# First score tiles of dense and latent keys as one product, latent keys half a head ahead, and a split wait in the output tiles

## Chip, cores and metric

The kernel runs on one core of a Trainium2 chip. The metric is the time of one execution in microseconds on the device; several runs are summed up by their median. The engines are called by the names of the profile: PE (TensorE), PEld (its weight loads), DVE (VectorE), ACT (ScalarE), POOL (GpSimd) and SP (SyncE), whose queue issues the DMAs.

## What is computed

One transformer layer in fp32 on x of 1024 rows and 512 columns. The attention has 32 query heads of 128 columns, and each query is used twice: against dense keys and values that four heads share (8 groups of four heads), and against latent keys and values that each head has for itself. The two softmaxes are separate.

```python
x = hidden_states                       # 1 x 1024 x 512, after layer norm
q, k, v = x @ w_q, x @ w_k, x @ w_v     # 32 heads of q; 8 of k and v
lq = x @ w_lq                           # 128 columns
lk, lv = lq @ w_lk, x @ w_lv            # 32 heads each
q, k, lk = rope(q), rope(k), rope(lk)   # t * cos + rotate_half(t) * sin
attn = causal_attn(q, repeat(k, 4), repeat(v, 4), 1 / sqrt(128))
lat = causal_attn(q, lk, lv, 1 / sqrt(128))
x = x + attn @ w_o + lat @ w_lo
x = x + ffn(layernorm(x))               # dense product, router over 8 experts, LoRA
```

## The kernel before

**Numbers.** Every fp32 product is made as three matmuls in fp32r, each operand being split into a high and a low part: high by low, low by high, high by high (lines 514, 515 and 516, in the helper `mm3`). The high part is a copy on ACT (line 815, `X_hi`), the low part a subtraction, on DVE for the probabilities (line 1113, `PT_lo`) and on POOL for weights, keys, queries and outputs (line 1363, `X_lo`).

**Windows, slots and pieces.** The 32 heads run one after the other. A head has four windows, called w0 to w3 here: dense keys for query rows 0 to 511 and 512 to 1023, then latent keys for the same. A window has 4, 8, 4 and 8 slots, one for each block of 128 keys. In a slot PE does, in this order: the score tiles of the *next* window that the table TILE_SLOTS puts here (w3 makes those of the next head's w0), one "piece", the transposes of the probabilities of the block two ahead (line 587, into `bankT`), and the PV product of this block (into `bankO`). A piece is a part of a projection or of the output product: LK (half of the latent keys, n = 0 or 1), LV, Q, K, V, VT, and OUT0 or OUT1 (one output tile of 128 rows, whose first half is OT by Wo for the dense kind and whose second half is OT by Wlo for the latent kind). `pieces_of` gives the slot of each. A score tile is t = 0 to 3 of its window, of 128 to 512 columns in w0 and w2 and of 640 to 1024 in w1 and w3. Two score banks alternate; one of the two banks for pieces is half of the second score bank, so a piece's output is named `bankX` or `scores` in the trace.

**The other engines.** DVE takes a tile's row maximum and masks it (line 1107, `probs` and `nmax`), ACT exponentiates it in place (line 876), PE transposes it, ACT and DVE split the transposed block into `PT_hi` and `PT_lo`, PE multiplies. DVE also adds an output tile to `acc` (line 1140, from `bankX` or `scores`), scales a finished window's output by the inverse of its sums (line 1182, `o_raw`), and takes the low part of the output of some windows (line 1190, `OT_lo`). A rotary embedding goes: piece on PE, copy to `rot` on ACT, two half products with the sine on DVE (lines 1123 and 1124, `rot_half`), product with the cosine and sum on POOL (lines 1369 and 1371), high part on ACT, low part on POOL. `PTD` is the last, diagonal block of a window.

**Order.** Every engine has a queue written by hand, and semaphores stand between them: `row_maxed`, `exped`, `transposed`, `pt_lo`, `rope_lo` (a rotated tensor's low part is there), `x_ready` and `x_free` (a piece is made, its bank is free), `o_lo` and `w_lo` (low parts of outputs and weights). Weights come through `stage`, two slots that alternate: the load number n waits until the low part of n - 2 is made. `loads_of` gives the order of a head's loads. The chain of the engines repeats in the first three heads of a group; the fourth makes the next group's K and V besides. FIRST and FINAL are the first and the last head of all.

## Time and profile before

| what | us |
|---|---|
| median of 3 runs (lowest, highest) | 2037.39 (2037.15, 2038.4) |
| profiled execution | 2036.75 |
| its span in the profile | 2035.0 |
| PE busy in the span | 2018.2 (99%) |
| DVE busy | 1457.1 (72%) |
| ACT busy | 1203.7 (59%) |
| POOL busy | 889.9 (44%) |

The mean granted clock of PE was 0.998 of full speed. Busy times are sums of instructions, and PE's matmuls overlap one another, so an instruction's own duration is longer than its share of PE's time; that share is read from the starts of two neighbours. A row of the trace has the start in us from the span's start, the duration in us, engine, line, operation, output and inputs by the program's names, their shapes, and in brackets, where the engine was idle before, for how long and what released it.

### The profile page before, as it was taken

Reading aid. Unit: us, or ns where it says so; the run is one execution under the profiler, and the core shown is the slowest. Engines: PE = TensorE matmul, PEld = TensorE weight load, DVE = VectorE, ACT = ScalarE, POOL = GpSimd, SP = SyncE. Lnnn points to the kernel's source line nnn. Section 1 sums busy time; section 2 is a strip of 40 time slices with the busy share of each in tenths; the row PEclk is TensorE's granted clock in tenths of the full one; section 3 lists DMA queues with packets and bytes.
Section 4 is the critical chain, followed back from the end, with each engine's and each line's share of the span. In section 5 each row is a group of like instructions: output and inputs, shape, how many; then the busy total and the mean of one; then the engine's idle time right before and its main releaser. Section 6 shows DMA issues by size and latency. Waiting matters only on the chain.

```text
span 2035.0 us, 33416 instructions
## 1 busy us (share of the span) xinstructions
PE 2018.2 (99%) x11716; PEld 1753.1 (86%) x11716; DVE 1457.1 (72%) x2884; ACT 1203.7 (59%) x2505; POOL 889.9 (44%) x684
## 2 busy tenths in 40 slices
PE   8999999999999999999999999999999999999989
PEld 7888888888888888888888888888888888888877
DVE  7677776776777767777677776777776776777777
ACT  4666556565565656666566565666566565565651
POOL 5444544444443454444534454444544444443422
PEclk9999999999999999999999999999999999999999
DMA  3111111111111111112111111111111111111031
GB/s 108 47 34 44 48 28 38 34 49 37 38 39 39 33 44 37 44 28 49 33 44 37 39 39 28 49 34 44 48 28 41 32 49 39 37 39 38 23 68 42
DMA packets 101797, 83.78 MB, mean 41 GB/s; under 512 B 28152, under 2 KB 73848, under 8 KB 101632
## 3 DMA queue, kind: packets, MB, share of 16 engines
q1 hardware_dynamic: 101632, 81.65, 15.7%
q8 instruction: 95, 1.56, 0.3%
q14 instruction: 70, 0.57, 0.1%
...
## 4 chain that ended last, share of the span: by engine, by line
PE 97%; DVE 2%; ACT 1%; POOL 0%; issue 0%; DMA 0%; DVEq 0%; ACTq 0%
PE bankT L587 13%; PE scores L514 12%; PE scores L516 12%; PE scores L515 12%; PE bankX L514 9%; PE bankX L516 9%; PE bankX L515 9%; PE bankO L516 7%; PE bankO L515 7%; PE bankO L514 7%; PE scores L707 0%; PE scores L553 0%; DVE rot_half L1124 0%; DVE xnT_lo L1097 0%; ACT probs L876 0%
## 5 line engine op out<-in xcount | busy, mean ns | idle before, releaser
L815 ACT ACTIVATE PT_hi<-bankT 128x512 fp32r<-128x512 f32 (+2 forms) x640 | 337.5, 533 | 310.7 <-PE bankO L516 275.5
L1113 DVE TENSOR_TENSOR PT_lo<-bankT,PT_hi 128x512 fp32r<-128x512 f32 (+2 forms) x640 | 388.1, 607 | 175.7 <-ACT PT_hi L815 173.1
L876 ACT ACTIVATE probs<-probs,nmax 128x128 f32<-128x128 f32 (+7 forms) x512 | 393.9, 771 | 129.8 <-DVE nmax L1107 129.7
L1107 DVE CUSTOM_DVE_ANT_0 probs<-scores,mask 128x128 f32<-128x128 f32 (+7 forms) x512 | 379.2, 750 | 69.3 <-PE scores L516 68.0
L587 PE MATMUL bankT<-ident,probs 128*128 128x128 f32 x2304 | 382.7, 275 | 6.8 <-ACT probs L876 5.0
L587 PEld LDWEIGHTS bankT<-ident,probs 128*128 128x128 f32 x2304 | 279.6, 140 | 67.9 <-DVE PT_lo L1113 11.7
L1369 POOL TENSOR_TENSOR rot<-rot,cos 128x512 f32<-128x512 f32 x144 | 186.9, 1298 | 256.6 <-DVE rot_half L1124 256.6
L1363 POOL TENSOR_TENSOR OT_lo<-o_raw,OT_hi 128x512 fp32r<-128x512 f32 x63 | 98.3, 1560 | 319.9 <-ACT OT_hi L815 319.9
L815 ACT ACTIVATE OT_hi<-o_raw 128x512 fp32r<-128x512 f32 x128 | 146.7, 1146 | 139.7 <-DVE o_raw L1182 139.7
L1371 POOL TENSOR_TENSOR rot<-rot,rot_half 128x512 f32<-128x512 f32 x144 | 199.9, 1388 | 11.3
L1123 DVE TENSOR_TENSOR rot_half<-rot,sin 64x512 f32<-64x512 f32 x144 | 99.5, 691 | 135.3 <-ACT rot L815 132.3
L815 ACT ACTIVATE rot<-bankX 128x512 f32<-128x512 f32 x140 | 82.9, 592 | 101.9 <-PE bankX L516 101.9
L1124 DVE TENSOR_TENSOR rot_half<-rot,sin 64x512 f32<-64x512 f32 x144 | 140.6, 976 | 2.0
L514 PE MATMUL scores<-LKT_hi,QT_lo 128*128 128x384 f32 (+5 forms) x384 | 138.7, 361 | 0.2 <-POOL LKT_lo L1363 0.2
L1363 POOL TENSOR_TENSOR QT_lo<-rot,QT_hi 128x512 fp32r<-128x512 f32 x64 | 91.8, 1435 | 103.5 <-ACT QT_hi L815 103.5
L514 PE MATMUL bankO<-PT_hi,V_lo 128*128 128x512 f32 (+2 forms) x320 | 136.4, 426 | 0.0
L514 PE MATMUL bankO<-PT_hi,LV_lo 128*128 128x512 f32 (+2 forms) x320 | 136.2, 426 | 0.0
L1140 DVE TENSOR_TENSOR acc<-bankX,acc 128x512 f32<-128x512 f32 x133 | 91.7, 690 | 61.1 <-PE bankX L516 61.1
L514 PE MATMUL scores<-KT_hi,QT_lo 128*128 128x384 f32 (+5 forms) x384 | 133.0, 346 | 0.3 <-DVE nmax L1107 0.3
L516 PE MATMUL scores<-LKT_hi,QT_hi 128*128 128x384 f32 (+5 forms) x384 | 131.8, 343 | 0.0
L515 PE MATMUL scores<-LKT_lo,QT_hi 128*128 128x384 f32 (+5 forms) x384 | 131.5, 342 | 0.0
L516 PE MATMUL scores<-KT_hi,QT_hi 128*128 128x384 f32 (+5 forms) x384 | 131.4, 342 | 0.0
...
## 6 DMA issues: line engine op xcount, KB each, us to landing
inv_b<-inverses SPq DMA_DIRECT2D x128, 256.0 KB, 3.9
stage<-in_L_attn_w_q SPq DMA_DIRECT2D x32, 256.0 KB, 4.8
stage<-in_L_attn_w_lv SPq DMA_DIRECT2D x32, 256.0 KB, 2.9
stage<-in_L_attn_w_o SPq DMA_DIRECT2D x32, 256.0 KB, 3.5
stage<-in_L_attn_w_lo SPq DMA_DIRECT2D x32, 256.0 KB, 2.6
acc<-in_L_attn_hidden_states SPq DMA_DIRECT2D x8, 256.0 KB, 4.9
stage<-in_L_attn_w_k SPq DMA_DIRECT2D x8, 256.0 KB, 5.0
stage<-in_L_attn_w_v SPq DMA_DIRECT2D x8, 256.0 KB, 5.0
```

The costliest lines, as they stand in the source:

```text
L514: pe.matmul(place, left[1], right[0], start=start, stop=False)
L515: pe.matmul(place, left[0], right[1], start=False, stop=False)
L516: return pe.matmul(place, left[0], right[0], start=False, stop=stop)
L587: mm = pe.transpose(bankT[j % 2][:, t * P:(t + 1) * P], probs[c][:, at:at + P], ident[:, :])
L815: return act.activation(place, src, ACT.Copy)
L876: act.activation(prob_tile(c, t), prob_tile(c, t), ACT.Exp, bias=nmax[:, c, t:t + 1], scale=-1.0, accum_out=rsum[:, c, t:t + 1]).then_inc( ...
L1107: dve.tensor_tensor_reduce(place, src, tile_view(mask[:, S - width:S], c), -SCALE, -MASKED, ALU.add, ALU.min, nmax[:, c, t:t + 1]).then_in ...
L1113: dve.tensor_tensor(pt_place(1, hh, w, j), bankT[j % 2][:, block_columns(c, j):CH], f32(pt_place(0, hh, w, j)), ALU.subtract).then_inc(pt_ ...
L1124: dve.tensor_tensor(rot_half[HALF:HD, half, :], rot[0:HALF, slot, :], sin[0:HALF, t], ALU.mult)\
L1363: return pool.tensor_tensor(place, src, f32(hi), ALU.subtract)
L1369: pool.tensor_tensor(rot[:, slot, :], rot[:, slot, :], cos[:, chunk(n)], ALU.mult).then_inc(rope_cos, 1)
L1371: pool.tensor_tensor(rot[:, slot, :], rot[:, slot, :], rot_half[:, half, :], ALU.add).then_inc(rope_sum, 1)
```

## The change

Four things are changed.

1. `KT` and `LKT` become the two halves of one tensor `keys_T` of 128 x 2 x 1024. In heads two to four of each group (24 heads) the first dense tile (w0, t = 0, 128 keys) and the first latent tile (w2, t = 0, 128 keys) are scored by one product of 256 columns, in w3 slot 4 of the head before. The latent tile no longer stands in w1 slot 1 of these heads. Its probabilities wait in a tensor of their own, `probs_ahead`, its maxima and sums in a third row of `nmax` and `rsum`. The table TILE_NO counts the tiles in the new order for all engines.
2. So the first half of the latent keys has to be made one head ahead: a piece LKA in w1 slot 4 of the first three heads of a group. The second half stays in w0 of the head itself, in slot 0 in place of slot 1 in heads two to four. DVE rotates LKA after the last row maximum of w1, two slots on; POOL adds before the low part of the output in w1; ACT makes the high part at the start of w2, after Wo_hi; POOL makes the low part between Wo_lo and Wlo_lo.
3. The loads change order: Wlk comes right after Wq, and Wlv0 ahead of Wo. ACT and POOL take Wlk in w1 in place of w3.
4. An OUT0 piece waits for Wo and the dense output before its first half, and for Wlo and the latent output only before its second. On POOL the low part of the first half of Q waits, in w3, until DVE has rotated the second half.

```diff
     if w == 0:
-        return {0: ("LK", 0), 1: ("LK", 1), **({3: ("LV", 0)} if more else {})}
+        return {**({0: ("LK", 0), 1: ("LK", 1)} if hh == 0 else {0: ("LK", 1)}), **({3: ("LV", 0)} if more else {})}
     if w == 1:
...
+        latent = {4: ("LKA", 0)} if hh < GROUP - 1 else {}
+        return {**({0: ("LV", 1)} if more else {}), **out, **ahead, **latent}
...
     if hh % 2:
-        return (["Wk", "Wv"] if hh == GROUP - 1 else []) + ["Wq", "Wo", "Wlo", "Wlk"]
+        return (["Wk", "Wv"] if hh == GROUP - 1 else []) + ["Wq", "Wlk", "Wo", "Wlo"]
...
-    return ["Wq", "Wlv0", "Wo", "Wlo", "Wlk", "Wlv1"]
+    return ["Wq", "Wlk", "Wlv0", "Wo", "Wlo", "Wlv1"]
...
+def tiles_at(g, hh, w, s):
+
+    if w == NW - 1 and (g, hh) == FINAL:
+        return []
+    to = (g, hh, w + 1) if w < NW - 1 else (*divmod(g * GROUP + hh + 1, GROUP), 0)
+    tiles = []
+    for t in range(TPC):
+        if TILE_SLOTS[w][t] == s:
+            if t or w != 1 or hh == 0:
+                tiles.append((*to, t))
+            if t == 0 and w == NW - 1 and to[1]:
+                tiles.append((*to[:2], 2, 0))
+    return tiles
...
                     spread_inverses(g, hh, 1)
-                    if hh == GROUP - 1 or "Wlv0" in loads_of(g, hh):
-                        fetch("Wo")
-                    fetch("Wlo")
+                    if hh == GROUP - 1:
+                        fetch("Wlk")
+                    if "Wlv0" in loads_of(g, hh):
+                        fetch("Wlv0")
+                    fetch("Wo", "Wlo")
...
+                if (w, t) == (0, 0) and hh:
+                    mm3(scores[0][:, 0, 0:2 * P].rearrange("p (k n) -> p k n", k=2), query,
+                        both(keys_T, ALL, ALL, slice(0, P)), True, True).then_inc(scored, 2)
+                    return
...
                 elif name == "OUT0":
+                    pe.wait_ge(w_lo, load_no(g, hh, "Wo") + 1)
+                    pe.wait_ge(o_lo[0], n_out_low(g, hh, 0))
+                    out_half(0, n, bank, 0)
                     pe.wait_ge(w_lo, load_no(g, hh, "Wlo") + 1)
                     pe.wait_ge(o_lo[0], n_out_low(g, hh, 1))
-                    mm = out_tile(0, n, bank)
+                    mm = out_half(0, n, bank, 1)
...
+                            if s == 0 and hh < GROUP - 1:
+                                act.wait_ge(scored, tiles_made(g, hh, 3))
+                                rope_high(rope_no(g, hh, "LKA", 0), rope_no(g, hh, "LKA", 0) % RING, LKT[0][:, 0:CH])
...
+                        for behind_by, name in ((1, "LK"), (2, "LKA")):
+                            at = s - behind_by
+                            if here.get(at, ("", 0))[0] == name:
+                                piece(g, hh, w, at, *here[at], piece_bank(g, hh, w, at))
...
                     if w == 1 and more:
                         if "Wlv0" in loads_of(g, hh):
                             fetched_low(g, hh, "Wlv0", Wlv0)
+                        if hh < GROUP - 1:
+                            rope_add(rope_no(g, hh, "LKA", 0), rope_no(g, hh, "LKA", 0) % RING, 0)
...
                     if w == 2:
                         fetched_low(g, hh, "Wo", Wo)
+                        if more and hh < GROUP - 1:
+                            rope_low(rope_no(g, hh, "LKA", 0), rope_no(g, hh, "LKA", 0) % RING, LKT, (ALL, chunk(0)))
                         fetched_low(g, hh, "Wlo", Wlo)
...
                     if w == 3 and more:
+                        pool.wait_ge(rope_half, rope_no(g, hh, "Q", 1) + 1)
                         rope_low(rope_no(g, hh, "Q", 0), rope_no(g, hh, "Q", 0) % RING, QT, q_at(0))
```

**PE in w1, slot 1.** The queue of the kernel before, from the PV product of slot 0 on (the names: PT are transposed probabilities, V the dense values, LKT the latent keys, OT the output of the head before):

```order
L514 MATMUL bankO<-PT_hi,V_lo 128x512 [waits o_scaled,pt_lo]
L515 MATMUL bankO<-PT_lo,V_hi 128x512
L516 MATMUL bankO<-PT_hi,V_hi 128x512
L514 MATMUL scores<-LKT_hi,QT_lo 128x128 [waits row_maxed,rope_lo]
L515 MATMUL scores<-LKT_lo,QT_hi 128x128
L516 MATMUL scores<-LKT_hi,QT_hi 128x128
L514 MATMUL bankX<-Wo_hi,OT_lo 128x512 [waits o_lo1,x_free]
L515 MATMUL bankX<-Wo_lo,OT_hi 128x512
```

The same place in the changed kernel:

```order
L559 MATMUL bankO<-PT_hi,V_lo 128x512 [waits o_scaled,pt_lo]
L560 MATMUL bankO<-PT_lo,V_hi 128x512
L561 MATMUL bankO<-PT_hi,V_hi 128x512
L559 MATMUL bankX<-Wo_hi,OT_lo 128x512 [waits o_lo1,x_free]
L560 MATMUL bankX<-Wo_lo,OT_hi 128x512
```

The three matmuls of the first latent tile are gone, and the output piece follows the PV product directly.

**DVE at the end of w1.** In the kernel before, from the row maximum of the last 512 columns wide tile on (`acc` is the sum of output tiles):

```order
L1107 ISA probs,nmax<-scores,mask 128x512 [waits scored]
L1107 ISA nmax 128x1
L1140 TENSOR_TENSOR acc<-scores,acc 128x512 [waits x_free,x_ready]
L1113 TENSOR_TENSOR PT_lo<-bankT,PT_hi 128x512 [waits pt_hi]
L1182 TENSOR_TENSOR o_raw<-bankO,inv_b 128x512 [waits inverses_loaded,pv_done,o_lo1]
L1113 TENSOR_TENSOR PT_lo<-bankT,PT_hi 128x384 [waits pt_hi]
```

In the changed kernel:

```order
L1170 ISA probs,nmax<-scores,mask 128x512 [waits scored]
L1170 ISA nmax 128x1
L1186 TENSOR_TENSOR rot_half<-rot,sin 64x512 [waits rope_raw,rope_sum]
L1187 TENSOR_TENSOR rot_half<-rot,sin 64x512
L1203 TENSOR_TENSOR acc<-bankX,acc 128x512 [waits x_free,x_ready]
L1176 TENSOR_TENSOR PT_lo<-bankT,PT_hi 128x512 [waits pt_hi]
L1245 TENSOR_TENSOR o_raw<-bankO,inv_b 128x512 [waits inverses_loaded,pv_done,o_lo1]
```

The two halves of the rotation of LKA have come in ahead of the last sum.

**ACT and POOL in w2.** ACT in the kernel before, from the second exponential of w3's tiles on:

```order
L876 ACTIVATE probs,rsum<-probs,nmax 128x768 [waits row_maxed]
L815 ACTIVATE Wo_hi<-stage 128x512 [waits w_loaded1,x_ready]
L815 ACTIVATE PTD_hi<-bankT 128x128 [waits transposed,pv_done]
L876 ACTIVATE probs,rsum<-probs,nmax 128x896 [waits row_maxed]
L876 ACTIVATE probs,rsum<-probs,nmax 128x1024 [waits row_maxed]
L815 ACTIVATE Wlo_hi<-stage 128x512 [waits w_loaded0]
```

ACT in the changed kernel:

```order
L934 ACTIVATE probs,rsum<-probs,nmax 128x768 [waits row_maxed]
L873 ACTIVATE Wo_hi<-stage 128x512 [waits w_loaded0,x_ready]
L873 ACTIVATE keys_T_hi<-rot 128x512 [waits rope_sum,scored]
L873 ACTIVATE PTD_hi<-bankT 128x128 [waits transposed,pv_done]
L934 ACTIVATE probs,rsum<-probs,nmax 128x896 [waits row_maxed]
L934 ACTIVATE probs,rsum<-probs,nmax 128x1024 [waits row_maxed]
L873 ACTIVATE Wlo_hi<-stage 128x512 [waits w_loaded1]
```

One copy has come in, which waits for the sum on POOL and for the last tile of w3 on PE. POOL in the kernel before, in w1 and w2 of a head that loads Wlv0:

```order
L1363 TENSOR_TENSOR Wq_lo<-stage,Wq_hi 128x512 [waits w_hi]
L1363 TENSOR_TENSOR Wlv_lo<-stage,Wlv_hi 128x4x128 [waits w_hi]
L1363 TENSOR_TENSOR OT_lo<-o_raw,OT_hi 128x512 [waits o_hi]
L1363 TENSOR_TENSOR Wo_lo<-stage,Wo_hi 128x512 [waits w_hi]
L1363 TENSOR_TENSOR Wlo_lo<-stage,Wlo_hi 128x512 [waits w_hi]
L1369 TENSOR_TENSOR rot<-rot,cos 128x512 [waits rope_half]
L1371 TENSOR_TENSOR rot<-rot,rot_half 128x512 [waits rope_cos]
```

POOL in the changed kernel:

```order
L1426 TENSOR_TENSOR Wq_lo<-stage,Wq_hi 128x512 [waits w_hi]
L1426 TENSOR_TENSOR Wlk_lo<-stage,Wlk_hi 128x128 [waits w_hi]
L1426 TENSOR_TENSOR Wlv_lo<-stage,Wlv_hi 128x4x128 [waits w_hi]
L1432 TENSOR_TENSOR rot<-rot,cos 128x512 [waits rope_half]
L1434 TENSOR_TENSOR rot<-rot,rot_half 128x512 [waits rope_cos]
L1426 TENSOR_TENSOR OT_lo<-o_raw,OT_hi 128x512 [waits o_hi]
L1426 TENSOR_TENSOR Wo_lo<-stage,Wo_hi 128x512 [waits w_hi]
L1426 TENSOR_TENSOR keys_T_lo<-rot,keys_T_hi 128x512 [waits rope_hi]
L1426 TENSOR_TENSOR Wlo_lo<-stage,Wlo_hi 128x512 [waits w_hi]
```

Wlk_lo and the sum of LKA have come into w1, the low part of LKA between Wo_lo and Wlo_lo.

## Rows read from the trace of the kernel before

**Rows 1.** The page's chain that ended last: shares of the span by engine

```profile
PE 97%; DVE 2%; ACT 1%; POOL 0%; issue 0%; DMA 0%; DVEq 0%; ACTq 0%
```

**Rows 2.** Timeline of PE in w1, head three of group two

```profile
422.21 0.48 PE L514 MATMUL bankO<-PT_hi,V_lo 128*128 128x512 f32 x1
...
424.89 0.60 PE L587 MATMUL bankT<-ident,probs 128*128 128x128 f32 x4
...
426.01 0.28 PE L514 MATMUL scores<-LKT_hi,QT_lo 128*128 128x256 f32 x1
...
426.37 0.60 PE L587 MATMUL bankT<-ident,probs 128*128 128x128 f32 x4
426.73 0.48 PE L514 MATMUL bankO<-PT_hi,V_lo 128*128 128x512 f32 x1
...
428.89 0.27 PE L587 MATMUL bankT<-ident,probs 128*128 128x128 f32 x1
```

**Rows 3.** Timeline of PE in w3 of the same head, slots 3 and 4

```profile
454.73 0.40 PE L516 MATMUL bankO<-PT_hi,LV_hi 128*128 128x512 f32 x1
455.08 0.55 PE L587 MATMUL bankT<-ident,probs 128*128 128x128 f32 x3
...
456.15 0.22 PE L514 MATMUL scores<-KT_hi,QT_lo 128*128 128x128 f32 x1
...
456.84 0.40 PE L514 MATMUL bankX<-Wo_hi,OT_lo 128*128 128x512 f32 x1
```

**Rows 4.** Timeline of DVE from the rotation of Q0 into w3, same head

```profile
447.14 0.69 DVE L1123 TENSOR_TENSOR rot_half<-rot,sin 64x512 f32<-64x512 f32 x1 [2.90 <-ACT rot L815]
...
448.56 0.69 DVE L1113 TENSOR_TENSOR PT_lo<-bankT,PT_hi 128x512 fp32r<-128x512 f32 x1
449.17 0.68 DVE L1182 TENSOR_TENSOR o_raw<-bankO,inv_b 128x512 f32<-128x512 f32 x1
...
454.34 0.69 DVE L1113 TENSOR_TENSOR PT_lo<-bankT,PT_hi 128x512 fp32r<-128x512 f32 x1
```

**Rows 5.** DVE and PE, end of w1 and start of w2, same head

```profile
435.99 0.69 DVE L1140 TENSOR_TENSOR acc<-scores,acc 128x512 f32<-128x512 f32 x1 [0.87 <-PE scores L516]
437.12 0.69 DVE L1113 TENSOR_TENSOR PT_lo<-bankT,PT_hi 128x512 fp32r<-128x512 f32 x1 [0.44 <-ACT PT_hi L815]
...
439.73 0.19 PEld L514 LDWEIGHTS scores<-LKT_hi,QT_lo 128*128 128x128 f32 x1 [0.27 <-DVE nmax L1107]
```

**Rows 6.** ACT in w2, same head, and in the last head

```profile
442.82 0.28 ACT L815 ACTIVATE PTD_hi<-bankT 128x128 fp32r<-128x128 f32 x1 [0.26 <-PE bankT L587]
...
445.22 0.62 ACT L815 ACTIVATE Wlo_hi<-stage 128x512 fp32r<-128x512 f32 x1
...
508.35 0.62 ACT L815 ACTIVATE KT_hi<-rot 128x512 fp32r<-128x512 f32 x1
508.87 0.62 ACT L815 ACTIVATE Wo_hi<-stage 128x512 fp32r<-128x512 f32 x1
```

**Rows 7.** Timeline of POOL in w2 and w3, same head

```profile
445.91 1.28 POOL L1363 TENSOR_TENSOR Wlo_lo<-stage,Wlo_hi 128x512 fp32r<-128x512 f32 x1 [1.98 <-ACT Wlo_hi L815]
...
453.77 1.69 POOL L1363 TENSOR_TENSOR QT_lo<-rot,QT_hi 128x512 fp32r<-128x512 f32 x1 [2.49 <-ACT QT_hi L815]
```

**Rows 8.** Timeline of all engines at 498 us, in the group's last head

```profile
497.99 1.29 POOL L1363 TENSOR_TENSOR KT_lo<-rot,KT_hi 128x512 fp32r<-128x512 f32 x1 [1.31 <-ACT KT_hi L815]
498.02 1.80 DVE L1124 TENSOR_TENSOR rot_half<-rot,sin 64x512 f32<-64x512 f32 x1
```

**Rows 9.** Windows: length, PE, PEld, DVE, ACT, POOL busy, clock, DMA, GB/s

```profile
1943.00:1949.80 6.80, 6.48 (x21) 4.98 (x21) 4.19 (x9) 2.27 (x3) 3.86 (x4) 0.50 0.03 2
```

**Rows 10.** Timeline of POOL and ACT in w1, head three of group two

```profile
427.79 1.30 POOL L1363 TENSOR_TENSOR Wq_lo<-stage,Wq_hi 128x512 fp32r<-128x512 f32 x1 [2.11 <-ACT Wq_hi L815]
...
432.44 0.62 ACT L815 ACTIVATE Wlv_hi<-stage 128x512 fp32r<-128x512 f32 x1
```

**Rows 11.** The page's DMA issues: xcount, KB each, us to landing

```profile
stage<-in_L_attn_w_lv SPq DMA_DIRECT2D x32, 256.0 KB, 2.9
```

More of the change, by code:

```diff
@@ L81, in loads_of, with number_tiles @@
     if hh % 2:
-        return (["Wk", "Wv"] if hh == GROUP - 1 else []) + ["Wq", "Wo", "Wlo", "Wlk"]
+        return (["Wk", "Wv"] if hh == GROUP - 1 else []) + ["Wq", "Wlk", "Wo", "Wlo"]
     if (g, hh) == (KVH - 1, GROUP - 2):
-        return ["Wq", "Wo", "Wlo", "Wlk"]
-    return ["Wq", "Wlv0", "Wo", "Wlo", "Wlk", "Wlv1"]
-ROPE = ("Q", "K", "LK")
+        return ["Wq", "Wlk", "Wo", "Wlo"]
+    return ["Wq", "Wlk", "Wlv0", "Wo", "Wlo", "Wlv1"]
[11 more added lines that the diff above has]
+    return tiles
+def number_tiles():
+    order = [(*FIRST, 0, t) for t in range(TPC)]
+    for g in range(KVH):
+        for hh in range(GROUP):
+            for w in range(NW):
+                for s in range(BLOCKS[w]):
+                    order += tiles_at(g, hh, w, s)
+    last, ahead = [None, None], {}
+    for at in order:
+        ahead[at] = last[at[3] % 2]
+        last[at[3] % 2] = at
+    return {at: no for no, at in enumerate(order)}, ahead
+TILE_NO, AHEAD_IN_SCORES = number_tiles()
+ROPE = ("Q", "K", "LK", "LKA")
 X_BEFORE = 10
@@ L239, in attn_ffn_kernel @@
         Wlv0, Wlv1 = [[h[:, :, k * HD:(k + 1) * HD] for h in Wlv] for k in range(2)]
+        KT, LKT = [[h[:, kind, :] for h in keys_T] for kind in range(2)]
         f32 = lambda ap: ap.bitcast(F32)
@@ L463, in group_of_heads @@
                         else:
-                            fetch("Wq", "Wlv0" if "Wlv0" in loads_of(g, hh) else "Wo")
+                            fetch("Wq", "Wlk")
                     if not more:
@@ L555, in value_transposes, with out_half, score_tile @@
                 return mm
-            def out_tile(c, i, bank=0):
+            def out_half(c, i, bank, kind):
                 rows = slice((TPC * c + i) * P, (TPC * c + i + 1) * P)
-                mm3(banksX[bank], both(OT, ALL, 0, rows), both(Wo, ALL, ALL), True, False)
-                return mm3(banksX[bank], both(OT, ALL, 1, rows), both(Wlo, ALL, ALL), False, True)
-            def score_tile(no, parity, head, kind, c, t):
-                if not (isinstance(no, int) and no < 2):
-                    pe.wait_ge(row_maxed, no - 1)
+                return mm3(banksX[bank], both(OT, ALL, kind, rows), both((Wo, Wlo)[kind], ALL, ALL), kind == 0, kind == 1)
+            def score_tile(g, hh, w, t):
+                kind, c = WINDOWS[w]
+                parity, head = t % 2, hh
+                if AHEAD_IN_SCORES[g, hh, w, t]:
+                    pe.wait_ge(row_maxed, TILE_NO[AHEAD_IN_SCORES[g, hh, w, t]] + 1)
                 i = TPC * c + t
@@ L610, in piece @@
                     mm = mm3(bankX[:, :], both(Wlk, ALL, ALL), both(lqT, ALL, slice(n * CH, n * CH + CH)), True, True)
+                elif name == "LKA":
+                    pe.wait_ge(w_lo, load_no(g, hh, "Wlk") + 1)
+                    mm = mm3(banksX[bank], both(Wlk, ALL, ALL), both(lqT, ALL, slice(0, CH)), True, True)
                 elif name == "LV":
@@ L945, in group_of_heads @@
                         if w == 1 and s == (4 if hh == GROUP - 1 else 1) and more:
-                            act.wait_ge(x_ready, n_piece(g, hh, 0, 0))
+                            act.wait_ge(x_ready, n_piece(g, hh, 0, int(hh == 0)))
                             fetched(g, hh, "Wq", Wq)
+                        if w == 1 and s == (5 if hh == GROUP - 1 else 2) and more:
+                            act.wait_ge(x_ready, n_piece(g, hh, 0, int(hh == 0)))
+                            fetched(g, hh, "Wlk", Wlk)
                         if w == 1 and s == (6 if (g, hh) == FIRST else 4) and "Wlv0" in loads_of(g, hh):
@@ L1199, in group_of_heads @@
                             dve.wait_ge(exped, tiles_made(g, hh, w))
[L1200 to L1207 removed]
+                            dve.reciprocal(rinv[:, c, :], rsum[:, exp_sums(w), :]).then_inc(inverted, 1)
+                        for at in tiles_at(g, hh, w, s):
+                            if at == tiles_at(g, hh, w, TILE_SLOTS[w][w == 1])[0]:
+                                dve.wait_ge(transposed, block_no(g, hh, w, 0) + C_T)
+                            row_max(*at)
                         here = pieces_of(g, hh, w)
                         behind = here.get(s, ("", 0)) == ("Q", 1)
[L1210 removed]
+                        if s in here and here[s][0] not in ("LK", "LKA") and not behind:
                             piece(g, hh, w, s, *here[s], piece_bank(g, hh, w, s))
@@ L1363, in subtract, with rope_add @@
                 return pool.tensor_tensor(place, src, f32(hi), ALU.subtract)
-            def rope_add(no, slot, n, place=None):
-                half = n if place is None else place
+            def rope_add(no, slot, n):
+                half = no % 2
                 pool.wait_ge(rope_half, no + 1)
@@ L1389, in ropes @@
             def ropes(g, hh, name, places, at):
-                for n in range(2):
+                halves = range(1 if hh and name == "LK" else 0, 2)
+                for n in halves:
                     rope_add(rope_no(g, hh, name, n), rope_no(g, hh, name, n) % RING, n)
-                for n in range(2):
+                for n in halves:
                     rope_low(rope_no(g, hh, name, n), rope_no(g, hh, name, n) % RING, places, at(n))
```

124 lines of the change are left out of this document (59 added, 65 removed).

## The prediction, made before the changed kernel was run

> **What bounds the kernel now.** I read the chain that ended last first: PE carries 97% of it, DVE 2%, ACT 1% [rows 1]. An edit therefore counts by the PE time it removes, and by a delay on another engine only where PE would wait for it. Then I read PE's timeline through one head in order of time, head three of group two (408.8 to 467 us), because the 24 heads that are first, second or third in a group repeat with the same length. All times below are of that head unless said otherwise. "w0" to "w3" are the four windows, a slot is one block, from one PV product to the next. Then I read, on the same clock, what ACT, POOL and DVE do where PE waits: at the end of w1 and in w3.
>
> **Term A, the tile that goes.** In w1 slot 1 PV starts at 422.21 and the transposes behind it at 424.89: 2.68 us for PV, the first tile (128 columns) and one output piece. In slot 3, the same without a tile, it is 426.73 to 428.89: 2.16 us [rows 2]. The tile's place on PE is worth 2.68 - 2.16 = 0.52 us. The first tile is taken out of w1 in 24 heads: 24 x 0.52 = -12.5 us.
>
> **Term B, the tile that grows.** In w3 slot 4 the first two tiles take 456.15 to 456.84 = 0.69 us [rows 3]. A tile of 256 columns takes 426.01 to 426.37 = 0.36 us [rows 2], so the one of 128 takes 0.33. After the change both are 256 wide: 0.72, and 24 x 0.03 = +0.7 us. A + B = -11.8 us.
>
> A rule on column counts speaks against this. The Trainium skill, page "TensorE: Matmul & The Clock Gate", section "Back-to-back issue gap", gives for an isolated matmul a gap that grows with the columns, 56 ns for 128 and 109 ns for 256, so that merging two would save nothing; the same section calls this an undercount for narrow ones. Here three matmuls of 128 took 0.33 us and three of 256 took 0.36, so the trace disagrees; the result that the rule would give is the last rival.
>
> **The latent keys that move.** The first half of the next head's latent keys is now a piece in w1 slot 4, and w0 slot 0 has one half fewer. The same three matmuls of 512 columns leave one place and enter another, 24 times each: 0 on PE. Its rotation on DVE, two copies on ACT and three operations on POOL move with it, and three queues have to be looked at.
>
> **Term C, DVE at the end of w1.** The rotation (two operations, 447.14 to 448.56 = 1.42 us [rows 4]) now stands between the last row maximum of w1 and the last sum of an output tile. That sum begins at 435.99 after 0.87 us of waiting for PE, so DVE is free at 435.12 [rows 5]. The rotation would then last until 436.54. The sum behind it holds DVE for 0.69 us, but two such operations back to back begin 0.61 apart (448.56 and 449.17 [rows 4]). So PT_lo, which now begins at 437.12 after 0.44 us of idle, would begin between 437.15 and 437.23: 0.03 to 0.11 us late, 0.07 in the middle. PE's next tile is released by a row maximum further down DVE's queue, after 0.27 us of waiting [rows 5], so this goes to PE in full. I take 0.07 x 24 = +1.7 us; the bounds are 0, if DVE has a gap left before that row maximum, and 0.15 x 24 = +3.6, if the rotation's two halves lose another 0.04 at their starts.
>
> **Term D, ACT and POOL in w2, DVE in w3.** ACT has one copy more, the upper half of those keys, between Wo_hi and PTD_hi. The same pair, a copy of keys and then Wo_hi, stands in the last head of a group: 508.35 to 508.87, 0.52 us apart [rows 6]. PTD_hi stood at 442.82 after 0.26 us of idle, waiting for PE [rows 6]. The new copy waits for PE as well, for the last tile of w3 to be scored, which stands ahead of PTD_hi's transposes in PE's queue; so it starts between 442.56 and 442.82 and pushes PTD_hi by 0.26 to 0.52 us, 0.39 in the middle. The exponentials behind it and Wlo_hi (now 445.22) stand back to back and go with it. POOL's Wlo_lo waits for Wlo_hi; it runs 445.91 to 447.19 now [rows 7], and would end at 447.58 (447.45 to 447.71). POOL's own new lower half (about 1.3) fits in the 1.98 us that it idles before Wlo_lo.
>
> What this hits is DVE. The rotation for the query, Q0, starts at 447.14 [rows 4], just as Wlo_lo ends. At 497.99 the trace shows such a pair meet: POOL's KT_lo runs until 499.28, DVE's rotation, begun 0.03 later, takes 1.80 us in place of 0.69 and ends at 499.82, 0.54 after POOL [rows 8]. By that, the first half of Q0's rotation would end at 447.58 + 0.54 = 448.12 in place of 447.83: +0.29 us, 0.16 to 0.42 with the bounds of Wlo_lo's end. From there DVE and ACT are a serial chain up to the PT_lo of 454.34 to 455.03, for which PE waits: transposes that could start at 454.97 (454.73 and 0.24) start at 455.08 [rows 3, 4]. There is no slack, as PE already waits 0.11. 24 x 0.29 = +7.0 us (3.8 to 10.1).
>
> The Trainium skill's page "SBUF — State Buffer", section "Who interferes with whom", says that a DVE instruction with two SBUF inputs contends with a GpSimd instruction that reads SBUF, and that the lock on the ports they share is exclusive. The pair at 498 agrees that DVE is held until POOL ends; it needs 0.54 us after that, where an operation begun anew would need 0.69. What the rule would make of the sum is the second rival.
>
> **What costs nothing.** The split wait: the output piece of w3 slot 2 stands ahead of the very transposes that wait for DVE's chain, so time won before them is waited again there; cover gone, it is worth at most that wait, 0.1 x 24 = 2.4. Wlk is loaded earlier, onto POOL's and ACT's idle time in w1. POOL's new wait for the second rotation ahead of QT_lo: QT_lo now begins at 453.77 and takes 1.69, until 455.46 [rows 7]; behind the rotation (over by 454.34) it takes 1.3 and ends at 455.6, and PE wants it at 456.15 [rows 3]; 0.5 us to spare, and behind it POOL's queue has nothing due before. The last head: PE is at 0.50 of its clock there for 6.80 us, with 6.48 busy [rows 9]. If what changes ahead lets the clock stay up, up to 3.4 us are won; if the half of the keys that leaves its w0 falls into a wait, 0.7 is lost. I take 0.
>
> **Sum.** -11.8 + 1.7 + 7.0 = -3.1 us. The profiled execution took 2036.75 us (span 2035.0, 1.75 around it), so 2033.65; the median of the runs is 0.64 above it, so 2034.3.
>
> **Rivals.**
>
> 1. No meeting of Wlo_lo and the rotation. If ACT takes up its extra copy in gaps, D is 0: -10.1, and 2027.3. For it: 0.26 us of idle before PTD_hi, and everything upstream may shift a little too. Against it: the exponentials stand back to back up to Wlo_hi. 22%.
>
> 2. The blocked rotation begins anew when POOL ends: 447.58 + 0.69 = 448.27 against 447.83, +0.44, 24 x 0.44 = 10.6, sum +0.5, and 2037.9: no change. Against it the 0.54 of [rows 8]; for it that this is one place. 8%. (This is what the rule of the Trainium skill's page "SBUF — State Buffer", section "Who interferes with whom", would make of it if the loser of the lock starts only when it is free.)
>
> 3. Slower by the same meeting, longer. If the copy on ACT is held by PE for longer than to 442.69, the middle taken above, or lasts longer than 0.52, Wlo_lo ends later one for one, and so does the rotation; each 0.1 us is 2.4 us. The time passes 2041.5 when D is 0.59 us per head, that is Wlo_lo ending at 447.88, 0.30 later than worked out. At 0.5 later it is 2046. For it: ACT waits for PE at that place already [rows 6]. Against it: that tile is scored by a PE that is never late there. 10%.
>
> 4. Slower in the 15 heads that load Wlv0. Its load now goes out after POOL's Wq_lo, 427.79 + 1.30 = 429.09 [rows 10], and its copy on ACT (now 432.44) stands behind one more copy; Wlv_lo then ends at 432.44 + 0.62 + 0.52 + 1.30 = 434.88, 0.24 before the rotation of term C. With 0.9 us more it blocks that rotation for 0.5 us or over, 15 x 0.5 = +7.5. The copy could start at 432.96, so this needs a load that lands at 433.86, 4.8 us after it goes out, where w_lv's takes 2.9 [rows 11]. 5%.
>
> 5. The clock in the last head stays up: -3.4 more, 2030.9. 5%.
>
> 6. The merge saves PE nothing, because columns decide. A + B is then 0, the sum +8.7, and 2046.1. Against it the 0.33 and 0.36 us above. 2%.
>
> **How the numbers follow.** The forecast has 48%; with the bounds of C and D it reaches from 2030 to 2039 (C and D at their bounds, -1.7 - 3.2 and +1.9 + 3.1). A measurement of this kernel can tell about 0.2%, 4.1 us, from no change: faster is under 2033.3, slower over 2041.5. Of the 48, 18 lie below 2033.3 and 30 above. Faster: 18 + 22 + 5 = 45%. Same: 30 + 8 = 38%. Slower: 10 + 5 + 2 = 17%. The range reaches from rival 1 with the lower bound of C, 2026, to just over the forecast's own upper bound and rival 2 with C's half way up, 2040; what it leaves out is the slower cases, 17%.
>
> **What would show it.** A: w1 slot 1 has 2.16 us from PV to the transposes, and PE has 72 matmuls fewer. B: the two tiles of w3 slot 4 take 0.72. C: the last sum of w1 on DVE starts at about 436.5 relative to this head, with no idle ahead of it. D: DVE's first half of Q0's rotation lasts over 0.9 us, next to a Wlo_lo that ends inside it, and PE waits about 0.4 us at the transposes of w3. If that rotation takes 0.69, rival 1 holds; if it ends 0.69 after POOL, rival 2. The forecast is wrong as a whole if PE waits somewhere that it does not wait now.

## The result, and the profile after

The changed kernel takes 2033.0 us (median of 14 runs, 2031.13 to 2033.46) against 2037.06 us for the kernel before (14 runs, 2036.04 to 2038.4): a ratio of 0.9979, 95% interval 0.9971 to 0.9987. It is 0.2% faster. The forecast was 2034.3.

The profiled execution has a span of 2031.4 us where it was 2035.0. Three lines of its page, the span, the busy times and the chain that ended last:

```profile
span 2031.4 us, 33438 instructions
PE 2010.4 (99%) x11644; PEld 1749.1 (86%) x11644; DVE 1426.7 (70%) x2884; ACT 1205.9 (59%) x2505; POOL 870.4 (43%) x684
PE 86%; DVE 9%; ACT 3%; issue 2%; DMA 0%; POOL 0%; SPq 0%; ACTq 0%; DVEq 0%
```

PE has 72 matmuls fewer (11,644 for 11,716). In [rows 1] the chain lay on PE for 97%, now for 86%: PE waits for DVE and ACT at places where it did not wait before. Where, is told by the lengths of the windows. Each is the time from the first PV product of a window to that of the next; the table has after minus before, in us, the mean of one head:

| heads | w0 | w1 | w2 | w3 | sum over these heads |
|---|---|---|---|---|---|
| first of a group, 8 | 0.01 | 0.69 | 0.02 | 0.25 | +7.7 |
| second and third, 16 | -0.53 | 0.17 | 0.05 | 0.25 | -1.0 |
| fourth, 7 | -0.54 | -0.54 | -0.02 | 0.01 | -7.6 |
| the last of all | -0.94 | -1.63 | -0.03 | 0.02 | -2.6 |

The sum is -3.5 us, as is the difference of the two spans before rounding (2034.97 and 2031.44). All rows below are of head three of group two, as before; its windows begin 0.5 us later than in the kernel before at w0, and at nearly the same time at w1.

PE in w1, to be read beside [rows 2]: slot 1 from PV to the transposes, and the neighbouring slots.

```profile
422.19 0.48 PE L559 MATMUL bankO<-PT_hi,V_lo 128*128 128x512 f32 x1
...
422.98 0.39 PE L559 MATMUL bankX<-Wo_hi,OT_lo 128*128 128x512 f32 x1
...
424.35 0.60 PE L636 MATMUL bankT<-ident,probs 128*128 128x128 f32 x4
```

422.19 to 424.35 is 2.16 us, and was 2.68: the 0.52 of term A. The pair of tiles in w3, beside [rows 3]:

```profile
455.47 0.55 PE L636 MATMUL bankT<-ident,probs 128*128 128x128 f32 x3 [0.20 <-DVE PT_lo L1176]
...
456.55 0.28 PE L559 MATMUL scores<-keys_T_hi,QT_lo 128*128 128x256 f32 x1
...
457.27 0.40 PE L559 MATMUL bankX<-Wo_hi,OT_lo 128*128 128x512 f32 x1
```

456.55 to 457.27 is 0.72 us, term B. The first row is the wait that grew: it could have started at 454.88 + 0.24 = 455.12, so PE lost 0.35 us there where it lost 0.11. Of the difference 0.09 us are no loss of the head: the slot before is shorter by as much (2.51 us for 2.60), by the split wait.

What it waits for, DVE's timeline (first fence, the stretches of [rows 5] and [rows 4]), ACT's (beside [rows 6]) and POOL's (beside [rows 7]):

```profile
435.31 0.69 DVE L1186 TENSOR_TENSOR rot_half<-rot,sin 64x512 f32<-64x512 f32 x1
436.01 0.69 DVE L1187 TENSOR_TENSOR rot_half<-rot,sin 64x512 f32<-64x512 f32 x1
436.73 0.69 DVE L1203 TENSOR_TENSOR acc<-bankX,acc 128x512 f32<-128x512 f32 x1
437.33 0.68 DVE L1176 TENSOR_TENSOR PT_lo<-bankT,PT_hi 128x512 fp32r<-128x512 f32 x1
...
447.34 0.88 DVE L1186 TENSOR_TENSOR rot_half<-rot,sin 64x512 f32<-64x512 f32 x1 [2.90 <-ACT rot L873]
448.24 0.69 DVE L1187 TENSOR_TENSOR rot_half<-rot,sin 64x512 f32<-64x512 f32 x1
...
454.73 0.69 DVE L1176 TENSOR_TENSOR PT_lo<-bankT,PT_hi 128x512 fp32r<-128x512 f32 x1
```

```profile
442.84 0.63 ACT L873 ACTIVATE keys_T_hi<-rot 128x512 fp32r<-128x512 f32 x1
443.38 0.26 ACT L873 ACTIVATE PTD_hi<-bankT 128x128 fp32r<-128x128 f32 x1
...
445.70 0.62 ACT L873 ACTIVATE Wlo_hi<-stage 128x512 fp32r<-128x512 f32 x1
```

```profile
433.79 1.30 POOL L1426 TENSOR_TENSOR Wlv_lo<-stage,Wlv_hi 128x512 fp32r<-128x512 f32 x1 [4.79 <-ACT Wlv_hi L873]
...
446.40 1.28 POOL L1426 TENSOR_TENSOR Wlo_lo<-stage,Wlo_hi 128x512 fp32r<-128x512 f32 x1 [1.05 <-ACT Wlo_hi L873]
...
454.77 1.28 POOL L1426 TENSOR_TENSOR QT_lo<-rot,QT_hi 128x512 fp32r<-128x512 f32 x1 [3.11 <-DVE rot_half L1187]
```

The meeting of term D is there. Wlo_lo lasts until 447.68; the rotation half that starts at 447.34 ends at 448.22, 0.54 after it, as in [rows 8]. The PT_lo for which PE waits starts 7.39 us after the rotation and started 7.20 after it in [rows 4]: 0.19 us.

One loss stands nowhere in the prediction. In w0 of heads two to four a piece of 0.69 us has gone, but the window is 0.53 to 0.54 us shorter. The trace of all engines in w0 slot 2 of the changed kernel:

```profile
414.07 0.69 DVE L1186 TENSOR_TENSOR rot_half<-rot,sin 64x512 f32<-64x512 f32 x1
...
415.49 1.23 DVE L1170 CUSTOM_DVE_ANT_0 probs<-scores,mask 128x1024 f32<-128x1024 f32 x1
...
416.76 1.15 ACT L934 ACTIVATE probs<-probs,nmax 128x1024 f32<-128x1024 f32 x1 [1.75 <-DVE nmax L1170]
...
418.05 0.14 PEld L636 LDWEIGHTS bankT<-ident,probs 128*128 128x128 f32 x1 [0.17 <-ACT probs L934]
```

PE's transposes wait for the last exponential, this one for its row maximum, and the row maximum for the rotation of the latent keys' second half, which stands ahead of it in DVE's queue. In the kernel before, PE came to these transposes at 417.80, just behind the exponential's end at 417.77, and its weight loads show no wait there.

### The profile page after: what moved, and what is told of

It reads as the page before. It is cut to its first block, busy times and chain, and to the rows that moved or that the text cites. A ratio compares the mean times of both kernels' runs of the same rounds, so it can differ in the third digit from the quotient of the medians.

```text
span 2031.4 us, 33438 instructions
## 1 busy us (share of the span) xinstructions
PE 2010.4 (99%) x11644; PEld 1749.1 (86%) x11644; DVE 1426.7 (70%) x2884; ACT 1205.9 (59%) x2505; POOL 870.4 (43%) x684
## 3 DMA queue, kind: packets, MB, share of 16 engines
q1 hardware_dynamic: 101632, 81.65, 15.9%
## 4 chain that ended last, share of the span: by engine, by line
PE 86%; DVE 9%; ACT 3%; issue 2%; DMA 0%; POOL 0%; SPq 0%; ACTq 0%; DVEq 0%
PE scores L559 11%; PE scores L561 11%; PE scores L560 11%; PE bankT L636 10%; PE bankX L559 8%; PE bankX L561 8%; PE bankX L560 8%; PE bankO L561 6%; PE bankO L560 6%; PE bankO L559 6%; DVE PT_lo L1176 2%; DVE rot_half L1187 2%; ACT OT_hi L873 1%; DVE OT_lo L1253 1%; DVE rot_half L1186 1%
## 5 line engine op out<-in xcount | busy, mean ns | idle before, releaser
L934 ACT ACTIVATE probs<-probs,nmax 128x256 f32<-128x256 f32 (+7 forms) x480 | 381.5, 796 | 145.8 <-DVE nmax L1170 145.8
L1170 DVE CUSTOM_DVE_ANT_0 probs<-scores,mask 128x256 f32<-128x256 f32 (+7 forms) x480 | 372.1, 782 | 66.7 <-PE scores L561 65.2
L559 PE MATMUL scores<-keys_T_hi,QT_lo 128*128 128x384 f32 (+5 forms) x744 | 264.4, 355 | 0.3 <-DVE nmax L1170 0.3
L561 PE MATMUL scores<-keys_T_hi,QT_hi 128*128 128x384 f32 (+5 forms) x744 | 256.0, 344 | 0.0
L560 PE MATMUL scores<-keys_T_lo,QT_hi 128*128 128x384 f32 (+5 forms) x744 | 256.0, 344 | 0.0
L1186 DVE TENSOR_TENSOR rot_half<-rot,sin 64x512 f32<-64x512 f32 x144 | 104.4, 725 | 135.2 <-ACT rot L873 132.2
L1426 POOL TENSOR_TENSOR keys_T_lo<-rot,keys_T_hi 128x512 fp32r<-128x512 f32 x80 | 103.4, 1293 | 177.1 <-ACT keys_T_hi L873 177.1
L559 PEld LDWEIGHTS scores<-keys_T_hi,QT_lo 128*128 128x128 f32 x744 | 139.8, 188 | 24.6 <-DVE nmax L1170 10.5
L560 PEld LDWEIGHTS scores<-keys_T_lo,QT_hi 128*128 128x128 f32 x744 | 140.0, 188 | 11.7
L561 PEld LDWEIGHTS scores<-keys_T_hi,QT_hi 128*128 128x128 f32 x744 | 139.7, 188 | 10.3
```

Source lines behind the costliest of these rows:

```text
L559: pe.matmul(place, left[1], right[0], start=start, stop=False)
L560: pe.matmul(place, left[0], right[1], start=False, stop=False)
L561: return pe.matmul(place, left[0], right[0], start=False, stop=stop)
L934: act.activation(tile_of(w, t), tile_of(w, t), ACT.Exp, bias=nmax[:, exp_sums(w), t:t + 1], scale=-1.0, accum_out=rsum[:, exp_sums(w), t:t ...
L1170: dve.tensor_tensor_reduce(place, src, tile_view(mask[:, S - width:S], c), -SCALE, -MASKED, ALU.add, ALU.min, nmax[:, exp_sums(w), t:t + 1 ...
L1186: dve.tensor_tensor(rot_half[0:HALF, half, :], rot[HALF:HD, slot, :], sin[HALF:HD, t], ALU.mult)
```

## The experiments

"Lock" is short here for what [rows 8] show: of a rotation half on DVE and a POOL operation that overlap, the one that starts second is held until the first ends. The theory: the changed kernel loses time at two places, at the lock of Wlo_lo and the rotation in w3, and at the row maximum behind the rotation in w0; the split wait is worth nothing, and the merge is worth PE's time of one narrow tile. Each kernel is the changed one with one edit. The times of the changed kernel to compare with are 2033.0 us and the windows above.

**The lock in w3: a shorter Wlo_lo.**

```diff
-                        fetched_low(g, hh, "Wlo", Wlo)
+                        if more and hh < GROUP - 1 and (g, hh) != FIRST:
+                            no = load_no(g, hh, "Wlo")
+                            pool.wait_ge(w_hi, no + 1)
+                            subtract(Wlo[1][:, 0:P], stage[:, no % 2, 0:P], Wlo[0][:, 0:P]).then_inc(w_lo, 1)
+                        else:
+                            fetched_low(g, hh, "Wlo", Wlo)
```

> The changed kernel, but POOL makes the low part of Wlo for 128 of its 512 columns only (heads one to three of each group, the first head of all excepted; the low part of the other 384 columns is left out). ACT's queue is unchanged. In the changed kernel Wlo_lo runs 446.40 to 447.68 in head three of group two and DVE's rotation half beside it takes 0.88 us. Theory (D: DVE is held by the lock until POOL ends): Wlo_lo ends about 1 us earlier, the rotation half takes 0.69, and w3 falls from 16.66 to about 16.45 us in 23 heads: 23 x 0.2 = -4.8, so 2028.2 against the changed kernel's 2033.0. Rival (w3 is longer because of the split wait or POOL's new wait, not the lock): w3 stays at 16.66, 2033.

Measured: 2028.15 us (ratio to the kernel before 0.9959, interval 0.9946 to 0.9971). w3 of the 24 heads is 0.19 us shorter on average, and no other window of these heads moves by over 0.02. In head three of group two POOL's short Wlo_lo ends at 445.71 and the rotation half, from 446.21, takes its 0.69 us. ACT's queue and the split wait were as they are, so the loss in w3 is POOL's Wlo_lo beside the rotation. The rival falls.

**The same without leaving anything out: Wlo_hi earlier on ACT.**

```diff
                         for at in tiles_at(g, hh, w, s):
+                            if w == 2 and at[3] == 3 and hh < GROUP - 1:
+                                fetched(g, hh, "Wlo", Wlo)
                             exp_tile(*at)
...
-                            fetched(g, hh, name, places)
+                            if s == 0 or hh == GROUP - 1:
+                                fetched(g, hh, name, places)
```

> The changed kernel, but in heads one to three ACT copies Wlo_hi between the last two exponentials of w2 in place of after them; all is computed. Theory (lock): Wlo_hi is done at about 445.1 in head three of group two, POOL's Wlo_lo starts behind the low part of LKA at 445.34 and ends at 446.6, before the rotation at 447.34, which takes 0.69; w3 falls to about 16.45: 24 x 0.2 = -5, so 2028. The last exponential ends 0.52 later, 446.27, when PE's transposes of w3 begin at 446.37. Rival: PE waits there, up to 0.2 per head, and the gain is given back: 2033.

Measured: 2028.62 us (0.9959, 0.9946 to 0.9971); w3 is 0.21 us shorter, w2 within 0.03 of what it was. Timelines of POOL and of DVE in this kernel:

```profile
444.56 1.29 POOL L1429 TENSOR_TENSOR Wlo_lo<-stage,Wlo_hi 128x512 fp32r<-128x512 f32 x1
```

```profile
446.62 0.69 DVE L1189 TENSOR_TENSOR rot_half<-rot,sin 64x512 f32<-64x512 f32 x1 [2.89 <-ACT rot L873]
```

Wlo_lo ends at 445.85, 0.8 us ahead of the rotation, which takes its 0.69 us again. PE does not wait for the later exponential: that ends at 445.52, and PE comes to the transposes of w3 at 445.66.

**The price of the lock: Wlo_hi in eight copies.**

```diff
+                            if s == 1 and hh < GROUP - 1:
+                                no = load_no(g, hh, name)
+                                act.wait_ge(w_loaded[no % 2], 16 * (no // 2 + 1))
+                                for k in range(8):
+                                    part = slice(k * CH // 8, (k + 1) * CH // 8)
+                                    done = copy(places[0][:, part], stage[:, no % 2, part])
+                                done.then_inc(w_hi, 1)
+                            else:
+                                fetched(g, hh, name, places)
```

> The changed kernel, but in heads one to three ACT makes Wlo_hi by eight copies of 64 columns in place of one of 512, so that it and POOL's Wlo_lo end later, by 0.4 to 0.5 us; all is computed. It tells the price of the meeting: by the theory of the lock DVE's first rotation half ends 0.54 after Wlo_lo whenever that is, and w3 grows one for one, 0.45 x 24 = +10.8, 2043.8 (the slower rival's place: each 0.1 us is 2.4). Rival (an operation that is held is throttled only, or the chain has slack): under half of it, below 2038.

Measured: 2048.88 us (1.0055, 1.0040 to 1.0071), 15.9 us over the changed kernel, which is 0.66 a head. The size was missed, because the eight copies cost more than thought. ACT's, POOL's and DVE's timelines of this kernel:

```profile
449.37 1.27 ACT L873 ACTIVATE Wlo_hi<-stage 128x64 fp32r<-128x64 f32 x8
450.54 0.58 ACT L873 ACTIVATE rot<-bankX 128x512 f32<-128x512 f32 x1
```

```profile
450.71 1.29 POOL L1434 TENSOR_TENSOR Wlo_lo<-stage,Wlo_hi 128x512 fp32r<-128x512 f32 x1 [1.72 <-ACT Wlo_hi L873]
```

```profile
451.23 1.32 DVE L1194 TENSOR_TENSOR rot_half<-rot,sin 64x512 f32<-64x512 f32 x1 [3.12 <-ACT rot L873]
```

449.37 to 450.54 is 1.17 us, where one copy and the next stand 0.52 apart [rows 6]: 0.65 more, and the head grows by 0.65 (w2 0.38, w3 0.27). So here is no slack, one for one. But it is not the lock's price alone: ACT's copy to `rot` now stands behind the eight with no idle, so the rotation itself starts later, by 0.22 us against PE's last PV product of w2 (446.73 in the changed kernel, 450.40 here). The lock's part is the half at 1.32 us in place of 0.88, 0.44 of the 0.65; it ends at 452.55, 0.55 after POOL.

**The row maximum in w0: the rotation behind it.**

```diff
-                        for behind_by, name in ((1, "LK"), (2, "LKA")):
+                        for behind_by, name in ((2 if hh else 1, "LK"), (2, "LKA")):
```

> The changed kernel, but in heads two to four DVE rotates the second half of the latent keys after the last row maximum of w0 (slot 2) in place of before it (slot 1). In the changed kernel w0 of these heads takes 12.88 us, 0.53 less than before, though a piece of 0.69 has left it; PE's transposes in slot 2 wait for the last exponential. Theory: the row maximum stands behind the rotation, and PE has lost the piece that covered this; with the row maximum first w0 takes 13.41 - 0.69 = 12.72: 23 x 0.16 = -3.7, so 2029.3. Rival (ACT's own queue sets that exponential): w0 stays at 12.88, 2033. Second rival (the later rotation makes PE wait for the keys or for DVE in w1): w1 grows by up to the rotation, 1.4 x 23, 2060.

Measured: 2028.9 us (0.9962, 0.9950 to 0.9975). w0 of the second and third heads takes 12.73 us, 0.15 less (0.11 on average in the fourth), and no other window of these heads grows by over 0.01 on average. Between the two profiled executions these heads give 3.0 of the 4.1 us and the last head 1.4; its length differs that much between traces of kernels that leave it alone (see its paragraph below). DVE and then ACT in w0 of this kernel:

```profile
414.38 1.23 DVE L1170 CUSTOM_DVE_ANT_0 probs<-scores,mask 128x1024 f32<-128x1024 f32 x1 [0.71 <-PE scores L561]
...
415.64 0.69 DVE L1186 TENSOR_TENSOR rot_half<-rot,sin 64x512 f32<-64x512 f32 x1
```

```profile
415.65 1.15 ACT L934 ACTIVATE probs<-probs,nmax 128x1024 f32<-128x1024 f32 x1 [1.01 <-DVE nmax L1170]
```

The row maximum now waits for PE, not for DVE, and the exponential is 0.74 us earlier, counted from the start of w0 (408.95 here, 409.32 in the changed kernel). Both rivals fall.

**The split wait, undone.**

```diff
                     pe.wait_ge(w_lo, load_no(g, hh, "Wo") + 1)
-                    pe.wait_ge(o_lo[0], n_out_low(g, hh, 0))
-                    out_half(0, n, bank, 0)
                     pe.wait_ge(w_lo, load_no(g, hh, "Wlo") + 1)
                     pe.wait_ge(o_lo[0], n_out_low(g, hh, 1))
+                    out_half(0, n, bank, 0)
```

> The changed kernel with the split wait alone undone: an output tile of w3 waits for both weights and both outputs before its first half. Theory (the split's cover is DVE's chain: what PE wins before its first half it waits again at the transposes of slot 3): w3's slot 2 grows by 0.09 us and the wait behind it falls by as much, 2033.0 within 0.5. Rival: the split is worth its 0.09 us, 24 x 0.09 = +2.1, 2035.1; more where Wlo_lo is late.

Measured: 2033.34 us (0.9982, 0.9973 to 0.9991), the changed kernel's time. In head three of group two the slot with the output piece goes from 2.51 to 2.77 us and the next from 1.45 to 1.19: the wait changes its place, and w3 stays. The place was expected, the size was not: 0.26 us for 0.09.

**The merge, undone, with the keys still ahead.**

```diff
-            if t or w != 1 or hh == 0:
-                tiles.append((*to, t))
-            if t == 0 and w == NW - 1 and to[1]:
-                tiles.append((*to[:2], 2, 0))
+            tiles.append((*to, t))
...
-                if (w, t) == (0, 0) and hh:
-                    mm3(scores[0][:, 0, 0:2 * P].rearrange("p (k n) -> p k n", k=2), query,
-                        both(keys_T, ALL, ALL, slice(0, P)), True, True).then_inc(scored, 2)
-                    return
...
-                            if t == 0 and w == 1:
+                            if t == 0 and w == 1 and hh == 0:
...
```

> The changed kernel with the merged tile alone undone: the first latent tile stands in w1 slot 1 of every head again, and the first dense tile is 128 columns wide; everything else (the latent keys half a head ahead, the loads, the split wait) stays. Theory (terms A and B): w1 of heads two to four is 0.52 us longer and w3 of heads one to three 0.03 shorter, 24 x 0.49 = +11.8, so 2044.8 against the changed kernel's 2033.0. Rival (columns decide, the merge saves PE nothing): 2033.

Measured: 2040.36 us (1.0013, 1.0004 to 1.0022), 7.4 us over the changed kernel, not 11.8. w1 grows by 0.34 us in the second and third heads and by 0.36 in the fourth, not by 0.52; w3 falls by 0.06. So PE's time in the tile is 0.34 us and the rest of the 0.52, 0.17 us, was something else. A row of PE's weight loads in the kernel before, at this tile, shows what:

```profile
423.06 0.19 PEld L514 LDWEIGHTS scores<-LKT_hi,QT_lo 128*128 128x128 f32 x1 [0.34 <-POOL LKT_lo L1363]
```

There the tile waited for the low part of its own keys. With the keys made half a head ahead the tile is scored without that wait, as POOL makes their low part in w2 of the head before: the row of the same load, in the kernel of this experiment, has none.

```profile
423.98 0.19 PEld L556 LDWEIGHTS scores<-keys_T_hi,QT_lo 128*128 128x128 f32 x1
```

**POOL's new wait, taken out.**

```diff
-                        pool.wait_ge(rope_half, rope_no(g, hh, "Q", 1) + 1)
```

> The changed kernel without POOL's wait for the second rotation ahead of QT_lo in w3. In head three of group two ACT's QT_hi ends at 453.91, so QT_lo could start at 453.99, where DVE's second rotation half starts at 454.01. Theory of the lock: whoever comes first has it; if POOL, the half ends 0.54 after QT_lo, at 455.8 in place of 454.70, and the transposes of slot 3 are about 1.1 us late: 24 x 1.1 = +26, 2059. If DVE is first, POOL is held and nothing changes: 2033 within 1. Rival (no lock on this pair): 2033 too, but with QT_lo at 453.99 for 1.3 us and the half at 0.69 beside it.

Measured: 2058.07 us (1.0102, 1.0088 to 1.0116), 25 us over the changed kernel; w3 grows by 1.1 us in 22 of the 24 heads. POOL, then DVE, in w3 of head three of group two:

```profile
458.70 1.29 POOL L1426 TENSOR_TENSOR QT_lo<-rot,QT_hi 128x512 fp32r<-128x512 f32 x1 [2.32 <-ACT QT_hi L873]
```

```profile
458.72 1.82 DVE L1187 TENSOR_TENSOR rot_half<-rot,sin 64x512 f32<-64x512 f32 x1
```

POOL is first by 0.02 us, and the half ends 0.55 after it. In the two heads where w3 does not grow (-0.05 and -0.04 us) the two start within 1 ns of each other; in the first of them POOL, then DVE:

```profile
153.50 1.83 POOL L1426 TENSOR_TENSOR QT_lo<-rot,QT_hi 128x512 fp32r<-128x512 f32 x1 [2.32 <-ACT QT_hi L873]
```

```profile
153.50 0.69 DVE L1187 TENSOR_TENSOR rot_half<-rot,sin 64x512 f32<-64x512 f32 x1
```

Here POOL is the one that is held. So it was in the kernel before: POOL started at 453.77, 0.15 after DVE's half (453.62), and took 1.69 us [rows 7]. The wait is what keeps the changed kernel from the other order.

**The rotation of LKA, shortened.**

```diff
-                    rotate(rope_no(g, hh, name, n), rope_no(g, hh, name, n) % RING, n, rope_no(g, hh, name, n) % 2)
+                    rotate(rope_no(g, hh, name, n), rope_no(g, hh, name, n) % RING, n, rope_no(g, hh, name, n) % 2,
+                           HALF if name == "LKA" else CH)
```

> The changed kernel, but DVE rotates 64 of the 512 columns of LKA only (the rest of that rotation is left out), so that it no longer holds up the last sum of w1. Theory (term C: that sum and the row maxima behind it are late by the rotation): w2 of heads one to three goes from 11.58 us back to 11.52, 24 x 0.06 = -1.4, 2031.6 against 2033.0. Rival (the longer w2 comes from ACT's extra copy): w2 stays at 11.58.

Measured: 2031.9 us (0.9976, 0.9966 to 0.9985). By the time alone it is not told from the changed kernel (0.9979, 0.9971 to 0.9987); the windows tell it. w2 of the second and third heads falls by 0.04 us, of the first by 0.01, 0.8 us in all. PE's wait for the next row maximum, the first row in the changed kernel and the second in this one, was 0.27 in [rows 5]:

```profile
439.93 0.19 PEld L559 LDWEIGHTS scores<-keys_T_hi,QT_lo 128*128 128x128 f32 x1 [0.33 <-DVE nmax L1170]
```

```profile
439.61 0.19 PEld L559 LDWEIGHTS scores<-keys_T_hi,QT_lo 128*128 128x128 f32 x1 [0.29 <-DVE nmax L1170]
```

Term C is that rotation, at about half its size.

**Both moves together.** The diffs of the early Wlo_hi and the late rotation in one kernel.

> The changed kernel with both moves that were faster alone: the late rotation of the second half of the latent keys, and Wlo_hi between the last two exponentials of w2. If they are independent the gains add: -4.1 in w0 and -4.4 in w3 from 2033.0, 2024.5. If one of them lives on the other's wait (what w0 wins is waited again in w3), it stays near 2028.5.

Measured: 2023.75 us (2022.88 to 2024.44), ratio to the kernel before 0.9932, interval 0.9919 to 0.9944. The gains add, and this is the fastest version: 9 us under the changed kernel. The chain of its page lies on PE again:

```profile
PE 95%; DVE 3%; ACT 1%; issue 1%; POOL 0%; DMA 0%; ACTq 0%; DVEq 0%
```

## Why the prediction held, and where it did not

The time, 2033.0, is 1.3 us from the forecast, and the lock that it put in the middle is there. But it is a sum in which misses cancel, so that the closeness is in part luck. By the prediction's own last sign, PE waiting somewhere that it did not wait before, the forecast as a whole was wrong: PE waits in w0 now. (Its lower bound, from its own terms, is 2029.4 and not 2030.) By the windows:

| step | predicted | measured | from |
|---|---|---|---|
| A, the tile that goes | -12.5 | -12.7 | w1: 0.17 - 0.69 in 16 heads, -0.54 in 7, 0.52 put for the last |
| B, the tile that grows | +0.7 | +0.7 | 0.72 for 0.69 |
| the keys that move | 0 | +3.6 | w0: -0.53 in place of -0.69, 23 heads |
| C, DVE at the end of w1 | +1.7 | +1.0 | w2: 0.02 x 8 and 0.05 x 16 |
| D, the lock | +7.0 | +5.3 | w3: 0.25 less B, 24 heads |
| the last head, beyond A and the keys | 0 | -1.4 | -2.6, of which 0.52 and 0.69 were due |

**A** was right in size, but only two thirds of it is what the prediction said. The 0.52 came from two slots whose difference held a wait for the keys' low part besides the tile; the idle column of PE's weight loads shows that wait, and PE's own rows do not. The merge is worth 0.34 us a head, the keys ahead 0.17.

**The keys that move** is the step that failed: "the same three matmuls of 512 columns leave one place and enter another, 24 times each: 0 on PE". They entered for 0.69 and left for 0.53. Three queues were looked at where the piece went, but not where it left: in w0 it had been the cover for a row maximum behind a rotation. The run with the late rotation gives the 0.15 us back.

**C** had the rotation's place right. Over the 24 heads w2 grew by 0.04 us on average for the 0.07 worked out. The 0.02 of the first heads is not clear of noise: their w2 differs by up to 0.03 between kernels that leave it alone.

**D** was right in place and kind, with 0.22 us for 0.29; the two runs that part the pair give back 0.19 and 0.21. Wlo_hi moved by 0.28 us against the rotation's start and not by the 0.39 assumed: PTD_hi moved by 0.36 (442.82 to 443.38, less the 0.20 by which the rotation starts later), and the exponentials were not quite back to back, so 0.08 went into their gaps. Rival 1, no meeting, is out by the row of 0.88 us; it is what the early Wlo_hi brings about, at 2028.6 where the rival had 2027.3 with the lock gone and nothing lost in w0.

**Rival 2**, an operation that begins anew, is out: the half ended 0.54 after POOL in the changed kernel, and 0.55 in two other kernels. The prediction called [rows 8] "one place", but the trace before held 44 rotation halves that start while a POOL operation has over 0.15 us to run, and all end 0.54 or 0.55 after it. One of them is in w0 of the same head, DVE and POOL:

```profile
417.32 1.68 DVE L1124 TENSOR_TENSOR rot_half<-rot,sin 64x512 f32<-64x512 f32 x1
```

```profile
416.78 1.67 POOL L1371 TENSOR_TENSOR rot<-rot,rot_half 128x512 f32<-128x512 f32 x1
```

The Trainium skill's page "SBUF — State Buffer", section "Who interferes with whom", has two-input operations of DVE contend with GpSimd's reads; that agrees in every pair read here.

**Rival 3**, the same meeting for longer, did not come up by itself; the eight copies brought it about, and with the later start of the rotation 0.65 us a head cost 15.9. **Rival 4** came within 0.22 us: Wlv_lo ended at 435.09 and the rotation of LKA started at 435.31, where 0.24 had been worked out. **Rival 6** is out by the run with the tile kept, since the kernel that keeps the separate tile takes 7.4 us more. The Trainium skill's page "TensorE: Matmul & The Clock Gate", section "Back-to-back issue gap", calls its 56 ns for 128 columns an undercount; the runs agree, 0.34 us for the three, 0.11 each.

**What costs nothing** did cost nothing in the two cases that were tried or read: the split wait moves a wait from one slot to the next, and QT_lo behind POOL's new wait ended at 456.05, 0.5 before PE's tile at 456.55. That wait on POOL was weighed as a cost alone; the run without it shows that it is worth 25 us.

**The last head** is open. Its stretch at half the clock is still there, 6.6 us long, as the windows of the changed kernel show (length, busy time of PE, PEld, DVE, ACT and POOL, granted clock, DMA share, GB/s; beside [rows 9]):

```profile
1939.20:1945.80 6.60, 6.41 (x21) 5.24 (x22) 3.85 (x6) 3.52 (x6) 1.12 (x2) 0.50 0.04 4
```

So rival 5 did not come true. The 1.4 us more were not tried, and they compare one trace with one: in the five kernels of the experiments whose edits do not reach the last head, its four windows take 51.7 to 53.3 us, where the changed kernel takes 52.7 and the kernel before 55.3.
